# Layer 0 cross attention: the negated row maxima written into the score banks by ScalarE, and y in column halves

### What does this kernel compute?

```python
ln_lat = layer_norm(latents, g2, b2)      # latents = layernorm(x), 1024 rows
q = ln_lat @ Wq
kv = jnp.concatenate([xn, ln_lat], axis=1) @ Wkv
...
weight = jnp.einsum('bhld,bhnd->bhln', q * scale, k * scale)
weight = jnp.where(full_mask[:, None, None, :], weight, neg)
weight = jax.nn.softmax(weight, axis=-1)
out = jnp.einsum('bhln,bhnd->bhld', weight, v)
return out @ Wout
```

### What was edited?

ScalarE turns the sign while it copies the turned maxima (`mrows`). A new pair of products, `spread`, multiplies ones by this row, so that each partition holds the negated maxima of all 512 queries; ScalarE copies them to `below`. Before the scores of a half step are made, ScalarE copies `below` into their bank (`seed`), and the three score products accumulate onto it. The y products are made as two column halves of 64 output partitions each. The early maxima use banks 0 to 5, `turn` comes a step earlier, and one reduction takes the place of two pairwise maxima and a multiplication on VectorE.

```diff
-        mxa, mc, mx = sb("mxa", [P, 2, 2, HN, TC]), sb("mc", [P, 2, HN, TC]), sb("mx", [P, HN, TC])
-        nm, mrows = sb("nm", [P, TC, P]), sb("mrows", [P, 2, CH], F32R)
+        mxa = sb("mxa", [P, 2, 3, HN, TC])
+        nm, mrows, below = sb("nm", [P, TC, P]), sb("mrows", [P, CH], F32R), sb("below", [P, HN, CH])
...
-        TURN_AT, SUMS_AT, SCALE_AT, Y_AT, REC_AT = 6, 1, 4, (5, 7), {2: (0, 1), 3: (2, 3)}
-        QUERY_AT, KEYS_AT = 0, {2: 0, 3: 1, 4: 2}
+        TURN_AT, SPREAD_AT, SUMS_AT, SCALE_AT, Y_AT, REC_AT = 5, 7, 1, 4, (7, 8), {2: (0, 1), 3: (2, 3)}
+        QUERY_AT, KEYS_AT = 0, {1: 2, 2: 0, 3: 1}
...
-        MAXIMA_AT = {0: (1, 2), 1: (1, 3), 2: (1, 4), 3: (1, 5), 4: (1, 6), 5: (1, 7), 6: (2, 8), 7: (2, 0), 8: (2, 1)}
-        NEGATED_AT = 5
+        MAXIMA_AT = {0: (1, 3), 1: (1, 4), 2: (1, 5), 3: (1, 6), 4: (1, 7), 5: (2, 8), 6: (2, 0), 7: (2, 1), 8: (2, 2)}
+        NEGATED_AT = 4
...
+            if q + 1 < Q and t == SPREAD_AT:
+                out += [("spread", q + 1, a) for a in range(HN)]
...
-        ahead = [(1, 8), (1, 0), (1, 1)]
+        ahead = [(1, 8), (1, 0), (1, 1), (1, 2)]
...
+        raised = [("turn", 0, 0), ("spread", 0, 0), ("spread", 0, 1)]
+        others = opened + between + raised + [o for q in range(Q) for t in range(NT9) for o in others_in(q, t)] + tail
         misc = {o: f"{o[0]}{o[1]}_{o[2]}" for o in others}
         items = early + ahead + [m for q in range(Q) for t in range(NT9) for m in maxima_in(q, t)]
         fills = [(misc[o], 6 + i % 2) for i, o in enumerate(others)]
+        fills += [(f"m{q}_{i}_{a}", 2 * (n % 3) + a if n < len(early) else 4 + a) for n, (q, i) in enumerate(items) for a in range(HN)]
...
-        fills += [(f"m{q}_{i}_{a}", 4 + a) for q, i in items for a in range(HN)]
...
+        def others_now(q, t, kinds_now):
+            return [o for o in others_in(q, t) if (o[0] == "spread") == kinds_now]
...
                     if t == 0:
-                        pe.wait_ge(*bk.read(misc["turn", q, 0], 0))
                         if cc == 0:
-                            pe.wait_ge(*bk.read(misc["k", u, 2], 0))
+                            pe.wait_ge(*bk.read(misc["k", u, 1], 0))
                         pe.wait_ge(*bk.read(misc["q", u, cc], 0))
                     keys, at = slice(t * P, t * P + keys_of(t)), slice(cc * CH, (cc + 1) * CH)
-                    for a in range(HN):
-                        pe.wait_ge(*bk.free(f"s{n}_{a}", 0))
-                    for i, (k, x) in enumerate(((kH, qH), (kL, qH), (kH, qL), (None, None))):
+                    pe.wait_ge(*seeded.at(0, HN * (n + 1)))
+                    for i, (k, x) in enumerate(((kH, qH), (kL, qH), (kH, qL))):
                         for a in range(HN):
-                            out = g.bk(bk.bank[f"s{n}_{a}"])[0:keys_of(t), :]
-                            if k is None:
-                                pe.matmul(out, ones_r[SIDE[a], 0:keys_of(t)], mrows[SIDE[a], q % 2, :], start=False, stop=True)\
-                                    .then_inc(bk.fill(f"s{n}_{a}"), 1)
-                            else:
-                                pe.matmul(out, k[SIDE[a], u % 2, keys], x[SIDE[a], u % 2, at], start=i == 0, stop=False)
+                            ins = pe.matmul(g.bk(bk.bank[f"s{n}_{a}"])[0:keys_of(t), :], k[SIDE[a], u % 2, keys], x[SIDE[a], u % 2, at],
+                                            start=False, stop=i == 2, skip_group_check=True)
+                            if i == 2:
+                                ins.then_inc(bk.fill(f"s{n}_{a}"), 1)
...
                             j = 2 * i + a
-                            ins = pe.matmul(out[:, a * D:(a + 1) * D], oT[:, x % 2, j * P:(j + 1) * P], wo[:, x // 2 % PAIRS, :], start=True, stop=True)
+                            for c in range(2):
+                                at = j * P + c * HD
+                                ins = pe.matmul(out[SIDE[c], a * D:(a + 1) * D], oT[:, x % 2, at:at + HD], wo[:, x // 2 % PAIRS, :],
+                                                start=True, stop=True, skip_group_check=True)
+                    elif kind == "spread":
+                        pe.wait_ge(*bk.read(misc["turn", x, 0], 0))
+                        ins = pe.matmul(out, ones_r[SIDE[i], :], mrows[SIDE[i], :], start=True, stop=True)
...
+                    for o in others_now(q, t, True):
+                        other(*o)
                     values(n)
-                    for o in others_in(q, t):
+                    for o in others_now(q, t, False):
...
+                def seed(half):
+                    n, a = divmod(half, HN)
+                    if n == Q * NT9:
+                        return
+                    r = keys_of(n % NT9)
+                    if n % NT9 == 0:
+                        act.wait_ge(*bk.read(misc["spread", n // NT9, a], 0))
+                    act.wait_ge(*bk.free(f"s{n}_{a}", 0))
+                    act.activation(g.bk(bk.bank[f"s{n}_{a}"])[0:r, :], below[0:r, a, :], ACT.Copy).then_inc(seeded.sem, 1)
...
                     for a in range(HN):
+                        if a:
+                            seed(HN * (n + 1) + 1)
                         act.wait_ge(*bk.full(f"s{n}_{a}", 0))
...
-                        act.activation(mrows[:, x % 2, :], src, ACT.Copy).then_inc(bk.release(name), 1)
+                        act.activation(mrows[:], src, ACT.Copy, scale=-1.0).then_inc(bk.release(name), 1)
+                    elif kind == "spread":
+                        act.activation(below[:, i, :], src, ACT.Copy).then_inc(bk.release(name), 1)
...
+                for half in range(HN + 1):
+                    seed(half)
                 for n in range(Q * NT9):
                     q, t = divmod(n, NT9)
                     probabilities(n)
+                    for o in others_now(q, t, True):
+                        other(*o)
+                    if n + 2 < Q * NT9:
+                        seed(HN * (n + 2))
                     if q and t == 0:
                         heads_out(q - 1)
                     if n:
-                        for o in others_in(*divmod(n - 1, NT9)):
+                        for o in others_now(*divmod(n - 1, NT9), False):
                             other(*o)
...
-                    link(dve.tensor_tensor(mx[:], mxa[:, q % 2, 0], mxa[:, q % 2, 1], ALU.max))
-                    link(dve.tensor_tensor(mx[:], mx[:], mc[:, q % 2], ALU.max))
                     if q:
...
-                    dve.tensor_scalar(nm[:].rearrange("p j (a s) -> p a j s", s=HD)[:, :, :, 0], mx[:], -1.0, None, ALU.mult).then_inc(nm_made.sem, 1)
+                    dve.tensor_reduce(nm[:].rearrange("p j (a s) -> p a j s", s=HD)[:, :, :, 0], mxa[:, q % 2].rearrange("p h a j -> p a j h"),
+                                      AXX, ALU.max).then_inc(nm_made.sem, 1)
```

More of the change, by code:

```diff
@@ L787, in others_in @@
             return out
-        opened = [("k", 0, i) for i in range(3)] + [("q", 0, 0)]
+        opened = [("k", 0, i) for i in (2, 0, 1)] + [("q", 0, 0)]
         between = [("q", 0, 1)] + [("v", 0, i) for i in range(VALUE_STEPS)]
         early = [(0, i) for i in range(9)]
-        ahead = [(1, 8), (1, 0), (1, 1)]
+        ahead = [(1, 8), (1, 0), (1, 1), (1, 2)]
         tail = [("sums", Q - 1, 0), ("y", Q - 1, 0), ("y", Q - 1, 1)]
-        others = opened + between + [("turn", 0, 0)] + [o for q in range(Q) for t in range(NT9) for o in others_in(q, t)] + tail
+        raised = [("turn", 0, 0), ("spread", 0, 0), ("spread", 0, 1)]
+        others = opened + between + raised + [o for q in range(Q) for t in range(NT9) for o in others_in(q, t)] + tail
         misc = {o: f"{o[0]}{o[1]}_{o[2]}" for o in others}
@@ L803, in stage_l0_xattn @@
         split_no = {o: i for i, o in enumerate(o for o in others if o[0] in "kq")}
+        HALF_SLOTS = Q * NT9 * HN
+        def others_now(q, t, kinds_now):
+            return [o for o in others_in(q, t) if (o[0] == "spread") == kinds_now]
         def used(n):
@@ L818, in stage_l0_xattn @@
         pv, added = g.ev("pv_done", Q * NK), g.ev("sums_added", Q * NK * HN)
-        masked, step = g.ev("ctx_masked", Q), g.ev("dve_step", 2 * Q + ROWS_LINKS)
+        masked, step = g.ev("ctx_masked", Q), g.ev("dve_step", ROWS_LINKS)
         spread, rooted = g.ev("ln_variance", 1), g.ev("ln_root", 1)
+        seeded = g.ev("scores_seeded", HALF_SLOTS)
         inverted, scaled = g.ev("inverted", Q), g.ev("heads_scaled", Q)
@@ L879, in maxima @@
                     pe.wait_ge(*bk.read(misc["q", u, cc], 0))
-                    pe.wait_ge(*bk.read(misc["k", u, 2], 0))
+                    pe.wait_ge(*bk.read(misc["k", u, 1], 0))
                     for a in range(HN):
                         pe.wait_ge(*bk.free(f"m{q}_{i}_{a}", 0))
+                        out = g.bk(bk.bank[f"m{q}_{i}_{a}"])
                         if i < 8:
                             j, half = divmod(i, 2)
```

(17 more changed lines are left out.)

### What did one profiled run look like?

One profiled execution on the slowest core, in us unless ns is written; L12 is line 12 of the kernel. 1 busy time (PEld: TensorE's weight loads), 2 busy tenths in 40 slices (PEclk: granted clock), 3 DMA queues, 4 the chain that ended last, 5 costly groups with the idle time before them and its releaser, 6 DMA issues. The chain is left out here.

```text
span 3186.1 us, 49434 instructions
## 1 busy us (share of the span) xinstructions
PE 2869.2 (90%) x18742; PEld 1952.6 (61%) x18742; DVE 1948.6 (61%) x3120; ACT 1457.5 (46%) x2409; POOL 1213.5 (38%) x1003
## 2 busy tenths in 40 slices
PE   7879999999999989999998697799788789899877
PEld 6745555555555538878885465799666456444455
DVE  6656676766666754224226775555546768777676
ACT  4324444444444444333323264577432644455664
POOL 0136666666666650000004441466233422222232
PEclk9979999999999989999999897899899899799989
DMA  3000000000000002111100004677400000000010
GB/s 99 17 1 1 1 1 1 1 1 1 1 1 1 1 16 60 47 40 50 51 21 32 22 1 133 207 197 199 138 1 2 19 11 1 2 1 1 1 34 27
DMA packets 108692, 115.06 MB, mean 36 GB/s; under 512 B 13875, under 2 KB 93773, under 8 KB 108461
## 3 DMA queue, kind: packets, MB, share of 16 engines
q1 hardware_dynamic: 94733, 98.18, 9.8%
q0 software_dynamic: 7488, 9.48, 1.6%
q10 hardware_dynamic: 6240, 4.26, 0.4%
HBM read 101.34 MB, written 11.47 MB: 35 GB/s over the span
## 5 line engine op out<-in xcount | busy, mean ns | idle before, releaser
L839 POOL TENSOR_TENSOR ws<-ws 128x512 f32<-128x512 f32 (+1 forms) x448 | 570.7, 1297 | 206.7 <-ACT ws L965 206.6
L1023 DVE TENSOR_REDUCE mxa<-ps 128x1 f32<-128x512 f32 x512 | 329.5, 685 | 289.3 <-PE ps L885 289.1
L965 ACT ACTIVATE ws<-ps 128x512 f32<-128x512 f32 x512 | 277.8, 594 | 278.6 <-PE ps L860 254.0
L873 PE MATMUL ps<-ws,v 128*64 128x512 f32 (+1 forms) x1152 | 311.6, 619 | 0.0
L1222 POOL TENSOR_TENSOR x<-x,ys 128x256 f32<-128x256 f32 x16 | 11.8, 738 | 506.5 <-DVE ys L1433 506.5
L3791 ACT ACTIVATE pT<-ps 128x1024 f32<-128x1024 f32 (+1 forms) x192 | 150.0, 812 | 104.6 <-PE ps L3706 104.4
L3804 DVE TENSOR_REDUCE mx<-ps 128x2 f32<-128x1024 f32 (+1 forms) x192 | 175.4, 953 | 35.3 <-PE ps L3692 29.9
L1877 POOL TENSOR_TENSOR e<-e,sm 128x1232 f32<-128x1232 f32 x48 | 107.9, 2247 | 173.3 <-DVE sm L2147 173.3
L2607 DVE TENSOR_TENSOR w_lo<-w2a,w_hi 128x2048 fp32r<-128x2048 f32 x39 | 89.4, 2293 | 101.1 <-ACT w_hi L2494 101.1
L2406 PE MATMUL ps<-xT,w1r 128*128 128x128 f32 x1248 | 148.0, 278 | 0.0
L2406 PEld LDWEIGHTS ps<-xT,w1r 128*128 128x128 f32 x1248 | 144.8, 195 | 0.0
(11 more groups left out here) (545 smaller groups left out, 7371.1 us busy)
## 6 DMA issues: line engine op xcount, KB each, us to landing
w1r<-in_f_w SPq DMA_DIRECT2D x39, 1024.0 KB, 5.3
w_raw<-in_c_h SPq DMA_DIRECT2D x32, 512.0 KB, 3.7
w2a<-in_f_w SPq DMA_DIRECT2D x8, 1024.0 KB, 13.1
w_raw<-in_c_w SPq DMA_DIRECT2D x32, 128.0 KB, 2.3
x<-in_x SPq DMA_DIRECT2D x1, 2048.0 KB, 8.4
moe_rows<-rowbuf ACTq DMA_DIRECT2D x4, 512.0 KB, 8.4
moe_acc<-x ACTq DMA_DIRECT2D x1, 2048.0 KB, 8.0
x<-moe_acc SPq DMA_DIRECT2D x4, 512.0 KB, 5.5
```

The costliest lines, as they stand in the source:

```text
L839: pool.tensor_tensor(now[0:r, :], now[0:r, :], pf[0:r, n % RING, a, :], ALU.add).then_inc(added.sem, 1)
L873: ins = pe.matmul(g.bk(3)[SIDE[a], :], v[0:r, u // 2 % 2, t, u % 2 * P + a * HD:u % 2 * P + (a + 1) * HD], pf[0:r, n % RING, a, :], start= ...
L965: act.activation(pf[0:r, n % RING, a, :], g.bk(bk.bank[f"s{n}_{a}"])[0:r, :], ACT.Exp, bias=bias)\
L1023: dve.tensor_reduce(mxa[:, q % 2, half, a, j:j + 1], g.bk(4 + a), AXX, ALU.max).then_inc(bk.release(f"m{q}_{i}_{a}"), 1)
```

### How long did it take before?

| | |
|---|---|
| median of three runs | 3188.6 us |
| the profiled execution | 3187.78 us |
| its span | 3186.1 us |
| mean granted TensorE clock | 0.945 |
| TensorE busy (PE) | 2869.2 us, 90% |
| VectorE busy (DVE) | 1948.6 us, 61% |
| ScalarE busy (ACT) | 1457.5 us, 46% |
| GpSimd busy (POOL) | 1213.5 us, 38% |
| last product of values and probabilities starts | 1169.5 us |

### What did the forecast say?

TensorE alone was taken to bound the stage. The terms, -66 + 8 + 10 + 31 - 5 - 2 = -24 us, were taken as -28 because the group-end stall may be partly hidden: 3160 us, range 3136 to 3186.

### Faster or slower?

About level: a run takes 0.31% less time than it did.

The kernel after the change takes 3178.4 us (median of nine runs, 3175.7 to 3180.1), against 3187.9 us before (nine runs, 3185.0 to 3190.9): 9.5 us less, ratio 0.9969, 95% interval 0.9958 to 0.9979. The prediction was 3160 us with a range of 3136 to 3186, so the side is right and the size is not: a third of the forecast gain came. The time itself lies near the slow end of the range.

What follows compares the result with a forecast made beforehand.

Steps and rivals of the forecast that it cites:

- early maxima: Three more banks for the early maxima were to save 2 us.
- spread products: Two spreading products per group added on TensorE, running side by side: 32 x 0.25 = 8 us more.
- What bounds the stage: TensorE alone bounds the stage where the change acts, busy throughout at full clock; ScalarE only 181 of each 400 us.
- The fourth product: Removing the fourth score product of each of 288 steps takes 0.23 us each, 66 us, off TensorE.
- The y products in column halves: The y products, made in column halves, should lose a little load time: 5 us for 64.
- The end of the group: In step 7, ScalarE's chain after the spread product lasts to 4.2 us, TensorE's work 3.25: 31 stalls, 31 us.
- The length of a seed: Seeds and spread copies on ScalarE take about 0.54 us each, 346 us in all.
- The ring in bare steps: In about 48 steps without extra work, ScalarE's loop takes 2.27 to 2.35 us against TensorE's 2.15: 10 us back.
- steps with extra work: Steps where TensorE has extra work hide the wait for ScalarE's exponential and seed, so they cost nothing.
- The strongest way to the other side: ScalarE, 84% busy in strict order, delays 240 steps with a copy by 0.3 us: 3230 us; slower given 0.10.

### Why the side was right and the size was not

**The main cause.** The change takes about 71 us of work off TensorE (66 for the fourth product and 12 for y, less 7 for the spread products), and about 61 us come back, since 9.5 are gained. In the trace of the kernel after, 49.0 us of them stand as idle time of TensorE that ended with a seed, a copy of the negated maxima that ScalarE writes into the score bank. The largest single part is the end of a group, where ScalarE first waits for the product that spreads the next group's maxima, and then owes two copies, a seed, an exponential and a seed before the next scores may start. With that wait cut and ScalarE's instructions kept, the kernel took 3148.0 us instead of 3178.4: some 30 us of the roughly 61 hang on this one wait. The remaining 30 or so are taken apart below, partly from traces only.

**What bounds the stage, right.** The prediction said that TensorE alone bounds it, at full clock. With only the fourth score product gone and nothing put in its place the kernel took 3128.9 us against 3187.1, a gain of 58 us, and steps without extra work went from 2.36 to 2.13 us.

**The fourth product, 66 us forecast.** The trace bears the 0.23 us per step out. Alone it gave 58; most of the missing 8 us lie in every fourth group, where TensorE then came to wait for three small VectorE operations on the row maxima (0.6 us longer instead of 0.23 shorter, seven times). These are one operation in the full change: `nm<-mxa` takes 0.18 us there, where `mx<-mx,mc` alone had a median of 1.17 in the kernel before. That this spares the full change the wait is read from the traces and was not run by itself.

**The y products in column halves, 5 us forecast, 11.5 measured.** Made alone, they brought the kernel to 3175.5 us. From the start of the values, through y, to the next scores it is 1.87 us instead of 2.07, 64 times. The forecast took the saving to be load time only and guessed its size. In the kernel before, y and its first load start together, 1.00 us after the values, and the next scores 1.06 us after y (604.82, 605.82, 606.88); in column halves the loads start ahead of y, 0.65 us after the values, y starts 0.90 us after the values, and the next scores 0.97 us after y (593.52, 594.17, 594.42, 595.39). What changed with it is that y now uses the array in the same shape as the values ahead of it (128*64 in the rows, 128*128 before). The Trainium skill, TensorEngine Tiling (Array Packing), Key Properties, says that changing the tiling mode drains TensorE, while different tiles can load and multiply in parallel. By that rule, one such change falls away per y here; the trace agrees, with 0.19 to 0.20 us for each y, though no run tells the drain from the overlap of the smaller loads. In the full change one of the two y of a group stands in step 7, where TensorE waits for ScalarE at the end in any case, so about half of this gain comes back there as a longer wait. The moving of the maxima to ScalarE was not run without the y halves; by the sizes here, an estimate, it gained only a few us by itself.

**The end of the group, 31 us forecast.** This was named as the worst place, with the right chain, and its length was nearly right: 4.2 us forecast for step 7, 4.41 measured. TensorE's own work there is about 3.0 (a step with y, 2.97 to 3.00 us at step 8) plus 0.23 for the spread products, so the stall is 1.2 us instead of 1.0, 37 to 39 us in all. The trace puts 39.1 us of idle time on TensorE at this place. The copies and the first seed went as forecast, with 0.54 us or less for each (602.41 to 603.90 for three). What was longer is the rest of the chain: the last seed starts 0.77 us after the exponential of the context tile, which takes 0.68, and the scores start 0.74 us after that seed (603.90, 604.67, 605.41), where the forecast had 0.54 for each.

**The length of a seed, taken too small.** The forecast took 0.54 us for each of ScalarE's instructions, from a pair of exponentials in 1.08. That holds for two that do not wait for each other. A seed is written into the bank that the exponential just before it has read, and the program makes it wait for the semaphore of that exponential's end. So it starts 0.63 us after that one (594.14 to 594.77), and the scores that wait for its end start 0.65 us later: 1.28 us, where the forecast had 1.18 with its 0.1 for the semaphore. The Trainium skill, ScalarE: Activation LUTs, What ACT_TABLE_LOAD costs, gives 186 ns + 0.833 N for an activation with immediate scale and bias, so an estimate of 612 ns at N = 512 and 399 at 256, and lets back-to-back ones overlap by about 93 ns. The rows agree on the lengths, with 602 ns and 0.39 us, and on the overlap of a pair of exponentials, about 0.10 us (1.08 us for two of 0.59). An exponential behind a seed overlaps it by 0.07 us (594.77 + 0.60 against 595.30), and between an exponential and the seed that waits for it there is no overlap.

**The ring in bare steps, 10 us forecast, about 15 found.** The ring is exponential, seed, next scores, next exponential; bare steps are those without extra work on TensorE. Steps of 2.27 to 2.35 us against 2.15 of TensorE's work were forecast. Step 4 without extra work came to 2.36 - 2.40 and step 6 to 2.45 on average: 24 x 0.23 + 32 x 0.3 = 15 us or so. Seeds of half the length for key tiles 2 to 8, on top of the cut wait, brought the bare step 4 back to 2.15 - 2.24 us and the kernel from 3148.0 to 3138.9, about 5 us of that in step 4. In step 4 it is the length of the seed, not the handing over, that counts. Not all of step 6 is ScalarE's: in 14 of the 32 groups of the kernel after, the second product of the maxima there starts 0.30 us after the first instead of beside it, since VectorE is still reading its bank. That is some 4 of the 15 us. One such place:

```profile
718.88 0.86 DVE L1067 TENSOR_REDUCE mxa<-ps 128x4 f32<-128x308 f32 x2
...
719.50 0.79 PE L891 MATMUL ps<-kH,qH 64*128 64x512 f32 x2
```

The pair of products takes 0.40 us elsewhere.

**The step that failed** is the size of what comes back through ScalarE. The forecast had 41 us for it, 31 at the end of a group and 10 in the bare steps, took another 4 off, since the stall at the end "may be hidden partly", and put the steps with extra work at nothing, as they were said to hide the ring. About 60 us came back. The stall at the end of a group was not hidden and was larger, about 38 us; the bare steps lost about 15; and the steps with extra work, mostly steps 0 to 3, lose 0.03 to 0.1 us each, about 7 us by an estimate from the lengths of the steps here and with the fourth product gone alone. The terms, forecast and found: removal 66 and 66; spread products -8 and -7; y 5 and 12; end of the group -31 and about -38; bare steps -10 and about -15; steps with extra work 0 and about -7; early maxima 2 and about -1 (the loop's first scores start at 210.6 us, 209.4 before). Found, they add up to 10 us, where 9.5 were measured. That y gave 7 us more than its guess made up for as much of the miss; this was luck.

**The strongest way to the other side** had ScalarE's order make every step with a copy wait 0.3 us more, for 3230 us. The mechanism is there at a third or less of that size, 0.03 to 0.1 us in most such steps: ScalarE is busy for 338 of 400 us, and most of its copies still find room.

**What stays open.** With the wait cut and the seeds shortened a group still takes 28.41 us, where TensorE's work alone adds up to 29.98 - 9 x 0.23 + 0.23 - 2 x 0.19 = 27.8. These 0.6 us, some 20 us in the stage, lie in step 6 (2.63 us, where a bare step of 2.13 and the spread products make 2.36), in step 7 (3.09 us) and in small parts in others. The wait for VectorE in step 6 is 0.13 us of them on average; no run took the rest apart.

### What carries over to other kernels?

Work taken off the bounding engine and given to an idle one is not free if it lands between two instructions that the bounding engine waits for: count the chain (exponential, seed, scores), not the busy share, and take dependent instructions at their full length. Where the new work begins with a product of the bounding engine itself, as at the group's end here, make that product a step earlier than its reader needs it. The run that cut this wait kept ScalarE's work but seeded every group with the maxima of the first, so its 30 us show what the wait costs; a kernel with right results and the earlier product, which needs a second buffer for `below`, was not run. And look at small rearrangements by themselves: the column halves of y gave 11.5 us alone, as much as the whole change.

### What did the runs show of the hardware that was not expected?

- The output products in two column halves, in the same array shape as the products ahead of them (128*64 after 128*64), took 0.19 to 0.20 us less for each y, although the number of products and weight loads doubles. Whether the shape or the overlap of the smaller loads does it is not shown.
- A VectorE operation on eight columns took 0.17 us with GpSimd idle and up to 1.2 us while GpSimd was adding (`nm<-mx` 0.17 us at 601.42, when GpSimd was idle, and 1.20 us at 549.08 in the run without the fourth product, in the midst of its sums). The reduction with one input that took its place stayed between 0.170 and 0.187 us in all 32 groups, though GpSimd was adding beside it in nearly all of them. With TensorE shorter, the slow form came onto its path.
- Two ScalarE instructions in a row overlap by 0.10 us (two exponentials) or 0.07 us (an exponential behind a seed). Where the second waits for a semaphore that the first gives at its end, it starts 0.03 us after that end (594.14 + 0.60 against 594.77).
